# Two-layer graph network: layer 0's projection, softmax and weighted sum in one stage, with the softmax in seven pieces

### Which function is being tuned?

```python
k = (x @ Wk.T + bk).reshape(N, H, dk)
q = (x @ Wq.T + bq).reshape(N, H, dk)
v = (x @ Wv.T + bv).reshape(N, H, dk)
qp = edge_weight[:, None, None] * rel_att[None]
att = ((q[dst] + qp) * k[src]).sum(-1) * inv_sqrt_dk
val = jnp.einsum('ehd,hdk->ehk', v[src], rel_msg)
m = jax.ops.segment_max(att, dst, num_segments=N)
e = jnp.exp(att - m[dst])
s = jax.ops.segment_sum(e, dst, num_segments=N)
w = e / s[dst]
h = jax.ops.segment_sum(w[..., None] * val, dst, num_segments=N)
return jax.nn.relu(h.reshape(N, D))
...
x = _layernorm(x + layer0(x, ...))
x = _layernorm(x + layer1(x, deg ** -0.5, ...))
```

### What was edited?

`project`, the first `segment_softmax` and `sum_layer0` become one block, `flow0`, whose loops are written out. The softmax of a piece of 28 columns is computed as soon as its seven turns are projected, with a running maximum; each piece's weights are relative to the total so far, and `handed` scales the running sum from piece to piece. The sums (`sum_step`) begin at turn 49, after the last projection. The exchanges between partitions now touch only one row for each partition, its first (`head`) and its last (`tail`): the scaling of the weights over all 196 columns is gone. Every turn of unnormalised sums is also stored to `sums_table`, from which one gather fetches the row that ends the first segment; the copies on ScalarE and the products on TensorE that picked these rows are gone. The normalised rows are written back into `rows` and scattered from there. `w_bases` is loaded again in `messages`.

```diff
+TC = 7
+W = TC * G
+NC = NG // TC
+KV = 3
+XS = 3
+LEAD = 3
+FIRST_STEP = TC + 1
+STEP_EVERY = 2
+EARLY_STEPS = 0
+DRAIN = 4
+SMALL_STEPS = NG + 2
+FETCH_AT = NG - 9
+TINY = 1e-30
+NONE = 1e30
+FAR = 3.0e38
+EPS = 1e-5
+SLOPE = 0.01
...
+STEP_TURNS = [FIRST_STEP + STEP_EVERY * k for k in range(EARLY_STEPS)] + list(range(NG, NG + NG + DRAIN - EARLY_STEPS))
+STEP_AT = {i: k for k, i in enumerate(STEP_TURNS)}
...
+def flow0(nc, m):
...
+        @block.gpsimd
+        def _(pool):
+            for i in range(NG):
+                s, u = i % 2, i // 2
+                if u > 0:
+                    pool.wait_ge(t_full[0], ends_before(i - 2, 0) + 1)
+                    pool.wait_ge(t_full[1], ends_before(i - 2, 1) + 1)
+                    pool.wait_ge(saved[s], 16 * u)
+                for e, landed in enumerate((src_in, dst_in)):
+                    for j in range(G):
+                        nc.gpsimd.indirect_dma_start(
+                            out=ends[:, s, e, j, :], out_offset=None, in_=m["x"][:, :],
+                            in_offset=bass.IndirectOffsetOnAxis(
+                                ap=gather_idx[:, i, e * G + j:e * G + j + 1], axis=0),
+                        ).then_inc(landed[s], 16)
+            for s in range(XS):
+                pool.wait_ge(x_out[s], 16 * len(range(s, NG, XS)))
+
+            def scatter(col):
+                nc.gpsimd.indirect_dma_start(
+                    out=m["x1_table"][:, :],
+                    out_offset=bass.IndirectOffsetOnAxis(ap=scatter_idx[:, col:col + 1], axis=0),
+                    in_=rows[:, 1 + col, :], in_offset=None, bounds_check=NODES - 1, oob_is_err=False,
+                ).then_inc(sent, 16)
+            for g in range(NG):
+                if g == FETCH_AT:
+                    pool.wait_ge(kept_first, 16)
+                    for s in range(4):
+                        pool.wait_ge(kept[s], 16 * len(range(s, NG, 4)))
+                    nc.gpsimd.indirect_dma_start(
+                        out=head[:, :], out_offset=None, in_=m["sums_table"].rearrange("p t d -> (p t) d"),
+                        in_offset=bass.IndirectOffsetOnAxis(ap=m["head_idx"][:, 0:1], axis=0),
+                    ).then_inc(s_head, 16)
+                pool.wait_ge(normed, g + 1)
+                for j in range(G):
+                    scatter(G * g + j)
...
+            def keep(g):
+                sp.wait_ge(summed, G * (g + 1))
+                sp.dma_start(m["sums_table"][:, 1 + G * g:1 + G * g + G, :], turn_of(g)).then_inc(kept[g % 4], 16)
...
+            def turn_sums(g, n, used):
+                pe.wait_ge(normed, g + 1)
+                pe.wait_ge(t_free[0], used)
+                for j in range(n):
+                    last = nc.tensor.transpose(ps_t[0][:, j * P:(j + 1) * P], rows[:, 1 + G * g + j, :], ident[:, :])
+                last.then_inc(t_full[0], 1)
+
+            def logits(g, n):
+                pe.wait_ge(t_free[0], sums_before(g) + 1)
+                for j in range(n):
+                    last = mm(ps_s[:, j * BASES:(j + 1) * BASES], x1_t[:, j * P:(j + 1) * P], m["base_att"][:, :],
+                              start=True, stop=True)
+                return last
+
+            def sum_step(i, k):
+                t, p, pp, ppp = (within(k - n) for n in range(4))
+                if t is not None:
+                    pe.wait_ge(hot_ready, t + 1)
+                    pe.wait_ge(t_free[1], hots_before(t))
+                    nc.tensor.transpose(ps_t[1][:, 0:P], hot[:, t % 2, :, :].rearrange("p j r -> p (j r)"),
+                                        ident[:, :]).then_inc(t_full[1], 1)
+                if pp is not None:
+                    turn_sums(pp, G, sums_before(pp))
+                if k >= 2:
+                    pe.wait_ge(small_read, k - 1)
+                if p is not None:
+                    pe.wait_ge(t_free[1], hots_before(p) + 1)
+                    last = mm(ps_s[:, 2 * G * BASES:3 * G * BASES], hot_t[:, p % 2, :], m["coef_blocks"][:, :],
+                              start=True, stop=True)
+                if ppp is not None:
+                    last = logits(ppp, G)
+                if k >= 1:
+                    last.then_inc(small_full, 1)
...
+            for i in range(LAST_TURN + 1):
+                if i + 1 < NG:
+                    turn_ends(i + 1)
+                if i < NG:
+                    project(i)
+                if STEP_AT.get(i - 1) is not None and STEP_AT[i - 1] <= SMALL_STEPS:
+                    sum_step(i, STEP_AT[i - 1])
+                if i == NG:
+                    gather_parts(0, HEADS)
+                    gather_parts(1, HEADS + 1)
...
+            def normalise(g, n):
+                act.wait_ge(scale_ready, g + 1)
+                if g < NG:
+                    act.wait_ge(kept[g % 4], 16 * (g // 4 + 1))
+                    if g < NG - 1:
+                        act.wait_ge(summed, G * (g + 1) + 1)
+                    else:
+                        act.wait_ge(s_tail, 1)
+                for j in range(n):
+                    last = nc.scalar.activation(rows[:, 1 + G * g + j, :], z[:, g % 4, j, :], ACT.Identity,
+                                                bias=shift[:, g % 2, j:j + 1], scale=rstd[:, g % 2, j:j + 1])
+                last.then_inc(normed, 1)
+
+            def copy_sums(g, n):
+                act.wait_ge(t_full[0], sums_before(g) + 1)
+                if g > 0:
+                    act.wait_ge(small_full, min(g + 2, SMALL_STEPS))
+                nc.scalar.activation(x1_t[:, 0:n * P], ps_t[0][:, 0:n * P], ACT.Copy).then_inc(t_free[0], 1)
+
+            def copy_hot(g):
+                act.wait_ge(t_full[1], hots_before(g) + 1)
+                if g >= 2:
+                    act.wait_ge(small_full, g - 1)
+                nc.scalar.activation(hot_t[:, g % 2, :], ps_t[1][:, 0:P], ACT.Copy).then_inc(t_free[1], 1)
...
+            for i in range(LAST_TURN + 1):
+                k, d = STEP_AT.get(i - 1), i + LEAD
+                if i + 1 < NG:
+                    copy_ends(i + 1)
+                if i % TC == 0 and 0 < i <= NG:
+                    act.wait_ge(s_grown, i // TC)
+                    nc.scalar.activation(grown[:, :, :], grown[:, :, :], ACT.Exp, scale=scale).then_inc(s_exp, 1)
+                if d < NG:
+                    x_deviation(d)
+                if k is not None:
+                    if within(k - 1) is not None:
+                        deviation(k - 1, G)
+                    if within(k - 2) is not None:
+                        normalise(k - 2, G)
+                if i < NG:
+                    copy_v(i, 0)
+                if d < NG:
+                    x_normalise(d, 0, CH // 2)
+                if i < NG:
+                    copy_v(i, 1)
+                if d < NG:
+                    x_normalise(d, CH // 2, CH)
+                if k is not None:
+                    if within(k) is not None:
+                        copy_hot(k)
+                    if within(k - 2) is not None:
+                        copy_sums(k - 2, G)
...
+            def weights_begin(n):
+                a, b, s = n * W, (n + 1) * W, n % 2
+                dve.wait_ge(s_att, 2 * TC * (n + 1))
+                for h in range(HEADS):
+                    last = scan(tops[:, s, h, :], m["pen_cont"][:, a:b], att[:, h, a:b],
+                                0.0 if n == 0 else tops[:, 1 - s, h, W - 1:W], ALU.add, ALU.max)
+                link(last)
+                for h in range(HEADS):
+                    last = scan(top[:, h, ::-1], m["pen_more_c"][:, a:b][:, ::-1], tops[:, s, h, ::-1], 0.0,
+                                ALU.add, ALU.max)
+                link(last)
+                tt(grown[:, :, 0:W], att[:, :, a:b], top[:, :, :], ALU.subtract)
+                if n == 0:
+                    nc.vector.memset(grown[:, :, W], 0.0).then_inc(s_grown, 1)
+                else:
+                    link(tt(grown[:, :, W], tops[:, 1 - s, :, W - 1], top[:, :, 0], ALU.subtract))
+                    ts(grown[:, :, W], grown[:, :, W], 0.0, None, ALU.min).then_inc(s_grown, 1)
+
+            def weights_end(n):
+                a, b, s = n * W, (n + 1) * W, n % 2
+                dve.wait_ge(s_exp, n + 1)
+                if n > 0:
+                    link(tt(kept_part[:, :], grown[:, :, W], totals[:, 1 - s, :, W - 1], ALU.mult))
+                for h in range(HEADS):
+                    last = scan(totals[:, s, h, :], m["cont"][:, a:b], grown[:, h, 0:W],
+                                0.0 if n == 0 else kept_part[:, h:h + 1], ALU.mult, ALU.add)
+                link(last)
+                link(tt(top[:, :, :], totals[:, s, :, :], over_heads(m["stops_c"][:, a:b], HEADS), ALU.mult))
+                for h in range(HEADS):
+                    last = scan(top[:, h, ::-1], m["more_c"][:, a:b][:, ::-1], top[:, h, ::-1], 0.0, ALU.mult, ALU.add)
+                link(last)
+                link(nc.vector.reciprocal(top[:, :, :], top[:, :, :]))
```

(180 more changed lines are left out.)

650 lines of the change are left out of this document (305 added, 345 removed).

### What does the profiler show before the change?

How to read it: one execution, slowest core, us unless ns; L and a number is a source line. 1 busy time by engine, 2 the same in 40 slices (tenths; PEclk the granted TensorE clock), 3 DMA queues, 4 the chain that set the end, 5 groups by cost and what they waited for, 6 DMA issues and landing times. The chain is left out here.

```text
span 1961.5 us, 31570 instructions
## 1 busy us (share of the span) xinstructions
PE 1511.3 (77%) x7145; PEld 1105.7 (56%) x7145; DVE 1319.4 (67%) x5004; ACT 954.5 (49%) x2708; POOL 1074.0 (55%) x1047
## 2 busy tenths in 40 slices
PE   0777777877710799994999999995999966877883
PEld 0545444545400688983555555554998964656662
DVE  4454554445458888883899999998771005999994
ACT  0454555555410677772333333333554532777774
POOL 3777777777500577776644444422777773343330
PEclk9777777676765565555999999997999986888776
DMA  2555665665400444441322222222666534888882
GB/s 76 176 180 169 186 184 181 186 186 167 152 20 0 126 137 138 136 138 47 116 95 95 95 95 96 96 80 82 213 201 191 181 112 164 258 263 270 265 257 91
DMA packets 156409, 289.25 MB, mean 147 GB/s; under 512 B 25371, under 2 KB 78999, under 8 KB 156363
## 3 DMA queue, kind: packets, MB, share of 16 engines
q1 hardware_dynamic: 110450, 181.00, 28.1%
q0 software_dynamic: 31424, 56.55, 12.2%
q10 hardware_dynamic: 14488, 51.22, 6.5%
HBM read 168.16 MB, written 128.38 MB: 151 GB/s over the span
## 5 line engine op out<-in xcount | busy, mean ns | idle before, releaser
L505 POOL DMA_INDIRECT gathered<-in_x,gather_idx x392 | 371.0, 946 | 151.2 <-issue 112.4
L1142 PE MATMUL ps_p_m<-bases_sb,gathered_t_m 128*128 128x512 f32 x784 | 358.3, 600 | 0.0
L1040 POOL DMA_INDIRECT x_table<-x_s,scatter_idx x197 | 200.1, 1016 | 186.2 <-ACT x_s L996 127.4
L1098 POOL DMA_INDIRECT gathered_m<-x_table,gather_idx x196 | 188.1, 960 | 196.4 <-PE ps_t_m L1123 138.4
L1407 POOL DMA_INDIRECT delta_table<-delta_s,scatter_idx x197 | 195.7, 994 | 124.3 <-ACT delta_s L1363 70.0
L1713 POOL TENSOR_TENSOR rows<-rows,a_all_o 128x1024 f32<-128x1024 f32 x49 | 117.2, 2394 | 205.0 <-DMA rows<-delta_table 180.9
L1212 DVE SCALAR_TENSOR_TENSOR even_m<-ps_p_m,coef_g_m,even_m 128x128 f32<-128x128 f32 x588 | 202.4, 344 | 36.2 <-ACT odd_m L1179 35.8
L1142 PEld LDWEIGHTS ps_p_m<-bases_sb,gathered_t_m 128*128 128x128 f32 x784 | 142.1, 191 | 142.4 <-issue 140.8
L614 DVE SCALAR_TENSOR_TENSOR q_sb<-rel_att_all,ew_sb,ps_q 128x128 f32<-128x128 f32 x196 | 55.1, 343 | 233.7 <-PE ps_kv L558 233.6
L589 ACT ACTIVATE xout<-xin,shift,rstd 128x128 f32<-128x128 f32 (+1 forms) x392 | 156.1, 480 | 113.9 <-DVE shift L624 111.7
L1212 DVE SCALAR_TENSOR_TENSOR odd_m<-ps_p_m,coef_g_m,odd_m 128x128 f32<-128x128 f32 x588 | 200.7, 341 | 0.0
(11 more groups left out here) (279 smaller groups left out, 3076.8 us busy)
## 6 DMA issues: line engine op xcount, KB each, us to landing
xd_s<-xd_kept SPq DMA_DIRECT2D x98, 256.0 KB
xin<-in_x SPq DMA_DIRECT2D x48, 512.0 KB, 4.7
x_table<-xout ACTq DMA_DIRECT2D x48, 512.0 KB
delta_table<-zeros_m SPq DMA_DIRECT2D x48, 512.0 KB
xg_s<-x_table SPq DMA_DIRECT2D x48, 512.0 KB, 4.3
rows<-x_table SPq DMA_DIRECT2D x48, 512.0 KB, 5.1
rows<-delta_table SPq DMA_DIRECT2D x48, 512.0 KB, 6.0
out<-rows ACTq DMA_DIRECT2D x48, 512.0 KB, 6.3
```

Of the source, the lines that this page charges most:

```text
L505: nc.gpsimd.indirect_dma_start(out=ends[:, s, e, j, :], out_offset=None, in_=m["x"][:, :], in_offset=bass.IndirectOffsetOnAxis(ap=gather_i ...
L1040: nc.gpsimd.indirect_dma_start(out=m["x1_table"][:, :], out_offset=bass.IndirectOffsetOnAxis(ap=scatter_idx[:, col + j:col + j + 1], axis= ...
L1098: nc.gpsimd.indirect_dma_start(out=ends[:, s4, j, :], out_offset=None, in_=m["x1_table"][:, :], in_offset=bass.IndirectOffsetOnAxis(ap=gat ...
L1142: last = mm(ps_p[:, j % 2, half, :, :], s_t, m["bases_sb"][:, half * 512:(half + 1) * 512], start=True, stop=True)
```

### What were the times without the change?

| what | value |
|---|---|
| median of 3 runs | 1967.26 us |
| profiled execution, its own time | 1963.21 us |
| its span in the trace | 1961.5 us |
| busy: PE, VectorE, ScalarE, GpSimd | 77%, 67%, 49%, 55% |
| last logits of the projection written | 547.7 us |
| softmax, first scan to last product | 562.9 to 639.6 us |
| `sum_layer0`: first operation; first and last scatter begin | 640.8; 651.4 and 910.3 us |
| first operations of `messages` | about 920 us |
| granted PE clock, 98 to 539 us; 700 to 900 us; 940 to 1020 us | 0.73; 0.54; 1.00 |
| busy of 100 us, from 700 to 800 us: PE, VectorE, ScalarE, GpSimd | 93.9, 85.4, 74.2, 77.1 us |
| one gather of the projection; the idle time before one | 0.946 us; mostly 0.28 us |
| ScalarE's square root of a turn's variances in the sum stage | 0.29 us |

### Faster or slower?

The kernel now needs 1.0% less time.

The changed kernel takes 1945.74 us (median of 4 runs, 1944.78 to 1949.28) against 1966.72 us before (median of 4 runs, 1966.09 to 1968.35): ratio 0.9895, 95% interval 0.9878 to 0.9912, so 21 us faster. The profiled execution took 1949.28 us with a span of 1947.6 us; the one of the kernel before took 1963.21 us with 1961.5 us.

A forecast was written before the change was run, and what follows sets the result against it. GpSimd's indirect transfers set the pace before; now a 6.0 us circle through ScalarE, TensorE and VectorE would. Last scatter 935 instead of 910 us, 25 us more, taken as 18 for higher-clock stretches: 1985 us, range 1937 to 2006.

The forecast's parts named there:

- The front: From last logits to first scatter: block ends and most full-width softmax work removed, first scatter 43 us earlier, minus 3 us setup.
- one piece (10 us): Softmax behind the last projection turn: six pieces hide in VectorE's idle half, one piece of about 10 us is left.
- exchanges of 14 and 17 us: Behind the last projection turn: two exchanges of four 2.3 to 2.6 us passes each plus transposes, 14 and 17 us.
- new setup: Added work in the merged block, 3 us, taken off the first scatter's gain of 43 us.
- The 608 us: Forecast start of the first scatter in the sum stage, about 608 us instead of 651 us.
- the sum stage's closed chain: Square root, normalisation, transposes, coefficients, logits and VectorE's step form a circle: about 6.0 us a turn instead of 5.3 us.
- stretches at the higher clock: A few stretches at TensorE's higher clock cut the loss from 25 us to 18 us.
- the store of the last sums: End of the sum stage: sums end near 883 us, last kept sums ready for the fetch near 888 us.
- one circle: Sum stage: the square root waits for VectorE's step, which needs TensorE's products; this one circle takes about 6.0 us a turn.
- The fetch's wait: GpSimd's fetch ahead of turn 40 waits for last kept sums, near 888 us; 37 scatters follow, 48 us.
- The other side: TensorE mostly at full clock, circle about 4.8 us, VectorE leads, last scatter near 887 us, 1944 us total; chance of faster 0.35.

### Why was the prediction wrong?

The change was forecast to cost about 18 us, 1985 us in all; it gained 21 us, 1945.74 us.

**The main cause of the measured outcome.** Two large terms nearly cancel. The front of the sum stage is 56 us shorter: the first scatter begins at 595.3 instead of 651.4 us, because six sevenths of the softmax run in VectorE's idle time during the projection and two block ends are gone (47 us: from the last logits to the first scatter 56.5 instead of 103.7 us; another 8.9 us come from an earlier end of the projection). Of the 47 us, 28.8 us are the pieces, as the run with one piece of full width shows; no run splits the other 18 us, but the gap at the first block end alone had been 15.2 us.

The stage behind it is 41.6 us longer, and 14.5 us are left at the last scatter. In the changed kernel a step of sums (one turn of four columns) takes 5.57 us, so the last sums are stored only at 847.8 us; the fetch of stored sums waits for them (28.8 us) and 37 scatters wait behind it. With the fetch moved to the last turn, 24 of the 41.6 us were gone. The 17.7 us that stayed are no wait for the step but GpSimd's own queue: 11.2 us in scatters that take longer than before, 5.2 us in one pause without a releaser, 1.3 us in the fetch. With both circles below opened the wait was gone as well, and 9.0 us stayed.

The pieces are necessary for the sign: with one piece of full width in the same merged stage the kernel took 1.0076 of the time before, with seven 0.9895, and its last scatter came 10.7 us later than before instead of 14.5 us earlier. The remaining difference to 21 us lies in the spread of single executions: the spans of the two profiled ones are 13.9 us apart, because the one before (1963.21 us) was 3.5 us below its median and the one after (1949.28 us) 3.5 us above.

**The front was sized right in its new work and wrong in its start.** The prediction counted one piece (10 us) and exchanges of 14 and 17 us; they took 10.5, 14.0 and 19 us. It let them start 3 us later than before, for new setup. They started 8.9 us earlier. GpSimd's last gather began 5.2 us earlier, because three idle times of 2.1 us between gathers are missing, and from there to the last logits 20.0 us passed instead of 23.7 us. The first scatter came at 595 us, not at 608 us. The 608 us are also not quite the sum of what was named: 547.7 + 3 + 10 + 14 + 17 us, and the 10.6 us that passed before from the first sum to the first scatter, make 602 us.

**The failed step: the sum stage's closed chain was right in kind and sized too long.** The prediction said that square root, normalisation, transposes, coefficients and logits follow one another, that VectorE's step can't finish without them, that TensorE's clock stays low, and that the step then takes 6.0 us. It took 5.57 us, at a granted clock of 0.50. What failed is the sum of whole durations, 0.3 + 1.65 + 1.1 + 0.6 + 1.7 + 0.7 us. Neighbours on one engine overlap. The normalisation begins 0.20 us after the start of a square root of 0.30 us, and three groups of matmuls of 1.11, 0.47 and 1.85 us, 3.43 us together, take 3.04 us from first start to last end. From there to the next square root it is 0.6 us, not 0.7 us. Over 47 steps 0.43 us are 20 us. With the 13 us of the front this is 33 of the 39 us by which the last scatter came ahead of the forecast (895.8 instead of 935 us). Of the rest, 3.4 us are the first two steps, which took 3.9 us each, and about 2 us the store of the last sums, which took 2.8 us instead of 5 us. The forecast had then taken 7 us off for stretches at the higher clock, and there were none. That this second error does not show in the total is chance: the two medians lie 7 us further apart than the two profiled executions.

**It named one circle, and there are two.** The second goes through ScalarE alone: its copy of the turned rows has one buffer and waits for the logits of the turn before, and the next square root stands behind the copy. Opening the way through VectorE (its last operation on the variances put ahead of its reading of the products) left the step at 5.52 us, opening the one through ScalarE (two buffers for the turned rows) left it at 5.57 us, and both together brought 4.6 us and 0.977 of the time before. Each edit alone would have been read as "not the cause". What the shorter step was worth is mostly the wait at the fetch: moving the fetch alone brought 0.9775. The Trainium skill (Perfetto Trace Analysis, "Identifying Performance Opportunities") says that the same gap repeating for a stretch, on the engine that should be saturated, can mean too few buffers. The trace has such a gap, 3.04 us in every step, on ScalarE, which is not the busiest engine there; a second buffer closed it to 1.05 us and gained nothing until the other circle was open.

**The fetch's wait was forecast and real.** One gather of stored sums stands ahead of the last nine turns of scatters and waits for all sums. The prediction had it end at 888 us with 48 us of scatters behind; it ended at 847.8 us with 48.0 us behind. Moved to the last turn, the kernel took 0.9775 of the time before and the last scatter came 24 us earlier. The wait itself is a result of the step: with both circles open GpSimd's idle time in front of the fetch was 0.3 us at the old place, the usual one.

**The other side came true by its number, not by its reason.** The prediction's 1944 us needed TensorE at the full clock and a step of 4.8 us. The clock stayed at 0.50 and the step was 5.57 us; the time came from a better front and a smaller loss. No term worked out only at the full clock was needed.

**One cost left out was small.** Each piece switches ScalarE to the exponential; the load of the table shows as 1.28 us before the last piece's exponential. The Trainium skill (ScalarE: Activation LUTs, "What ACT_TABLE_LOAD costs") gives about 1283 ns for the load itself, which agrees. Here it ran beside VectorE's last products and scans.

### What carries over to other kernels?

- Where engines wait for one another in a ring, follow every way back to the starting operation and time it from start to start; if two ways are within 0.1 us, only opening both shows anything.
- A queue that never waits can still get slower: compare its busy time and its pauses as well as its waits before the rest of a loss is put down to the engine that feeds it.
- A one-off operation in an in-order queue that waits for the end of another engine's work holds everything behind it: place it where its condition is met, or where little is left behind it.
- A long passage between two stages can be hidden in pieces if an engine idles in the stage ahead; size only the last piece, and check that the stage behind can keep the lead it is given.

### What did the runs show of the hardware that was not expected?

Scatters of GpSimd take longer when they begin during certain operations of VectorE. In the changed kernel 34 of 197 took 1.2 us or more. All 34 began while VectorE was in one of its two operations on 128x512 elements in a step (the product of rows and weights, L1085, and the residual sum behind it, L1053); four more began there and took 1.03 to 1.19 us, and none of the 159 others took over 1.05 us. Two steps of the timeline:

```profile
657.50 0.69 DVE L1085 TENSOR_TENSOR rows<-rows,att 128x512 f32<-128x512 f32 x1
...
657.64 1.40 POOL L642 DMA_INDIRECT x_table<-rows,scatter_idx  x1 [0.30 <-issue]
...
658.19 0.66 DVE L1053 SCALAR_TENSOR_TENSOR z_f<-rows,z_f 128x512 f32<-128x512 f32 x1
...
659.34 0.98 POOL L642 DMA_INDIRECT x_table<-rows,scatter_idx  x1 [0.30 <-issue]
...
663.06 0.69 DVE L1085 TENSOR_TENSOR rows<-rows,att 128x512 f32<-128x512 f32 x1
...
663.20 1.40 POOL L642 DMA_INDIRECT x_table<-rows,scatter_idx  x1 [0.31 <-issue]
```

Three scatters of 0.98 us, one of 1.40 us and four idle times of 0.30 us are 5.54 us, so for long stretches GpSimd keeps the step's 5.57 us without waiting for it, one scatter in each step meeting VectorE's pair. In the kernel before, the two operations stand 0.5 to 0.6 us apart, and 10 scatters took 1.2 us or more, all begun in one of them; there were 41 with the late fetch and 20 with both circles open. That VectorE's operations cause it is not shown: no run moved or removed them alone.

In the gather stage of the kernel before, GpSimd paused three times for 2.1 us, 142 us apart, with nothing in the profile that released it. The timeline of its queue:

```profile
172.73 0.95 POOL L505 DMA_INDIRECT gathered<-in_x,gather_idx  x1 [2.15 <-issue]
...
314.56 0.95 POOL L505 DMA_INDIRECT gathered<-in_x,gather_idx  x1 [2.07 <-issue]
...
456.45 0.95 POOL L505 DMA_INDIRECT gathered<-in_x,gather_idx  x1 [2.12 <-issue]
```

In the changed kernel's gather stage the only pause was 0.89 us, for a transfer. The stream of gathers is the same in both; what made the pauses was not tried, and it is open whether they belong to the code around it. Written-out code does not rid GpSimd of them altogether: in the sum stage the kernel before has none, and each of the six traces with the merged stage has one, of 3.2 to 5.7 us. In the changed kernel it is this one:

```profile
755.29 0.98 POOL L642 DMA_INDIRECT x_table<-rows,scatter_idx  x1 [3.69 <-issue]
```
Three times 1.8 us more than the usual 0.30 us would account for the 5.2 us by which the last gather came earlier.

TensorE's granted clock was 0.50 (1.2 GHz) from 588 to 900 us in the changed kernel. It stayed at 0.50 between 640 and 780 us when both circles were open and TensorE was busy for 106 instead of 88 us; it was 1.00 in `messages`, at 40.0 us busy of 40.
